# Written-out experts of four token groups beside the last sets' chains, in a one-core language-model kernel

## The chip, the cores and the metric

One core of a Trainium2 chip runs the whole program. The metric is the time of one execution on the device in microseconds (us). Five engines work in parallel, each through its own instruction queue in order, and they wait for one another on semaphores: TensorE (PE; its weight loads are shown as PEld), VectorE (DVE), ScalarE (ACT), GpSimd (POOL) and the queue that issues transfers (SyncE, SP).

## The reference

128 sequences of 128 tokens with 64 features go through three stages, in float32.

```python
h = tok_ref(...)                      # embedding, six transformer layers, layernorm
h = h + attn_ref(layernorm(h), ...)   # 4 heads; scores mixed with their transpose, 5 rounds of Sinkhorn
h = h + ffn_ref(layernorm(h), ...)    # 8 experts, the top 2 of them weighted

# attn_ref: la = log scores / tau
for _ in range(SINKHORN_ITERS):
    la = la - logsumexp(la, axis=-1, keepdims=True)
    la = la - logsumexp(la, axis=-2, keepdims=True)
# ffn_ref
probs = softmax(xt @ Wr + br); top_p, top_idx = top_k(probs, 2); weights = top_p / top_p.sum()
h = gelu(einsum('end,edh->enh', xe, W1) + b1); y = einsum('enh,ehd->end', h, W2) + b2
out = (weights[:, :, None] * take_along_axis(y_tok, top_idx)).sum(axis=1)
```

All eight experts are computed for every token, and their outputs are multiplied by gates, which are zero for the six experts that weren't picked.

## The kernel before

The program has four parts, each with its own memory: `embed`, `tower` (the six layers), `sinkhorn` and `experts`. Only the last two are touched. Activations stay in SBUF in `c.x`.

**`sinkhorn`** handles the 128 sequences in 16 sets of 8. `over_rounds` (L1163) calls, for k from -2 to 19, a `step` that is written out for each engine. A step works on several sets at once: the final layernorms of set k+2 (`average`, `variance`, `scaled`, `affine` with the letters f and a), scores, maxima and exponentials of set k+1 (`score`, `largest`, `shift`, `exp`; one of 8 units is half a head), the ten Sinkhorn products of set k (`product`, then `rows_out` on ACT, `turn` on PE, `factor` on DVE: a strictly serial ring), the weighting of the values for set k-1 (POOL `scale` twice, with powers on POOL; PE `weigh`, `back`, `turn_back`, `project_attended`; DVE `attended`, `result`), two further layernorms and the router of set k-2 (letters x and e; `turn_attended`, `route`, `router`, `high`, `low`), and the expert choice of set k-3 (`router_exp`, `probabilities`, `pick_first`, `pick_second`, `gates`), together with `turn_experts`, which lays out the experts' input `c.zt_split`. The order of the calls within `step` is the order on each engine, written by hand (PE from L1787, ACT from L1400, DVE from L1592, POOL from L1286). From k = 16 on only the last sets' later work is left: set 15's weighting, and the two layernorms and the choice of sets 14 and 15.

**`experts`** starts in a new block, after every engine has finished the one before. It transposes the gates (L1933), computes the offsets that ln_b gives through W1 (L1939), has DVE scale W1 and split it into two halves of 16 bits (L2016, L2020, L2023), writes the gates to DRAM and reads them back spread over the partitions (L1896, L1902). Then come 32 groups of 4 sequences with 8 experts each. For one expert PE does four products from W1 (L1964, here called hidden), ACT two GELUs (L2003, `gelus`), PE four products from W2 (L1976, here outputs; one in float32 counts twice in the trace), DVE one multiplication by the gates (L2049) and POOL one addition (L2070). PE does hidden of the next expert ahead of outputs of this one. Buffers between them are double. Two groups are written out, the other 30 are a loop over pairs of groups.

```python
                for x in range(EXPERTS):
                    e.tensor_scalar(w1[:, x], w1[:, x], bias[:, x, HALVES + 1:HALVES + 2], W1_UP,
                                    ALU.mult, ALU.mult).then_inc(s.w1_ready, 1)
```

The Sinkhorn kernels of even sets lie in `k_ij` and `k_ji`, those of odd sets in `c.xt`. Set 15, the last, is odd.

## Time and profile before

| what | us |
|---|---|
| median of 3 runs | 3734.91 |
| lowest and highest | 3732.04, 3737.65 |
| the profiled execution, its own time | 3734.07 |
| its span in the profile | 3732.2 |
| busy share of the span: PE, ACT, DVE, POOL | 93%, 75%, 68%, 58% |
| gate rows of one group read from DRAM, issue to landing, median | 6.2 |
| from the last Sinkhorn transposition to the first expert product | 3140.57 to 3207.53 |

The span is the time from the first to the last recorded instruction; the execution's own time is 1.9 us longer. A row of the timeline says when a group of like instructions started, how long it ran, its engine, line and operation, what it writes and reads, how many instructions it holds, and in brackets how long the engine sat idle before it and who ended that. Embedding and tower take the span to about 2349, Sinkhorn from there to 3192, and the experts the rest.

### The profile page before, as it was taken

The page shows a single profiled execution, that of the slowest core. Times are in us where ns is not written, and L with a number is a line of the kernel's source. Part 1 is how long each engine was busy: PE and PEld are TensorE (multiplying, and loading weights), DVE is VectorE, ACT ScalarE, POOL GpSimd, SP SyncE. Part 2 cuts the span into 40 slices and gives each one's busy share as a digit, 9 for nine tenths or more (in the row PEclk, how much of TensorE's full clock was granted, in tenths as well). Part 3 has the DMA queues.
Part 4 walks back from the last instruction along what each step waited for, and adds up shares of the span by engine and source line. Part 5 has one row for each costly group of instructions (what it writes and reads, how often), then busy time and mean ns, then how long its engine had stood idle before and what let it go on. Part 6 is the DMA issues. An engine that isn't in the chain of part 4 may idle for free. (4 is left out here: it accounts for less than half of the span.)

```text
span 3732.2 us, 139557 instructions
## 1 busy us (share of the span) xinstructions
PE 3470.1 (93%) x50593; PEld 2230.0 (60%) x50593; DVE 2540.5 (68%) x4872; ACT 2795.3 (75%) x6343; POOL 2174.2 (58%) x3042
## 2 busy tenths in 40 slices
PE   5999999999999999999999998499999996799999
PEld 3566656665666566656666665278888885344443
DVE  5888878888888788878888886346666764322222
ACT  2788888888888888888888887466666663466665
POOL 3777767776777677767777775135555554233333
PEclk8999999999999999999999999699999998799999
DMA  3333333333333333333333331000000000233332
GB/s 101 100 90 90 94 87 90 91 92 93 91 91 92 88 91 90 93 87 91 90 92 92 91 90 53 1 3 3 3 3 3 3 3 2 63 72 69 79 73 56
DMA packets 247585, 250.57 MB, mean 67 GB/s; under 512 B 42320, under 2 KB 242384, under 8 KB 242896
## 3 DMA queue, kind: packets, MB, share of 16 engines
q1 hardware_dynamic: 247120, 244.29, 23.6%
q8 instruction: 302, 4.95, 0.6%
q14 instruction: 163, 1.34, 0.1%
HBM read 138.81 MB, written 105.38 MB: 65 GB/s over the span
## 5 line engine op out<-in xcount | busy, mean ns | idle before, releaser
L404 DVE TENSOR_REDUCE mx<-scores 128x8 bf16<-128x1024 f32 x768 | 935.3, 1218 | 184.9 <-PE scores L838 184.5
L414 DVE TENSOR_TENSOR biased<-scores,bias 128x512 f32<-128x512 f32 x768 | 525.3, 684 | 183.0 <-PE scores L850 182.9
L594 POOL TENSOR_TENSOR rstd<-var,minus_half 128x4 f32<-128x4 f32 x384 | 395.8, 1031 | 321.5 <-DVE var L476 320.2
L677 ACT ACTIVATE prob<-scores 128x512 f32<-128x512 f32 x768 | 457.9, 596 | 142.7 <-PE scores L856 140.1
L680 ACT ACTIVATE prob<-biased 128x512 f32<-128x512 f32 x768 | 482.0, 628 | 100.9 <-DVE biased L414 95.6
L873 PE MATMUL attended<-prob,v 128*32 128x128 f32 x12288 | 486.2, 279 | 26.6 <-issue 14.6
L850 PE MATMUL scores<-neg_ident,mx 128*128 128x128 bf16 x6144 | 476.9, 221 | 15.8 <-DVE mx L404 14.1
L2003 ACT ACTIVATE m_hid<-m_bank,m_b 128x512 f32<-128x512 f32 x512 | 324.0, 683 | 204.2 <-PE m_bank L1964 204.2
L856 PE MATMUL scores<-bias,ident 128*128 128x512 f16 x1536 | 459.6, 381 | 0.0
L850 PEld LDWEIGHTS scores<-neg_ident,mx 128*128 128x128 bf16 x6144 | 360.3, 98 | 117.5 <-DVE mx L404 47.5
L873 PEld LDWEIGHTS attended<-prob,v 128*32 128x32 f32 x12288 | 292.8, 109 | 189.0 <-issue 109.9
L2070 POOL TENSOR_TENSOR m_total<-m_total,m_gated 128x256 f32<-128x256 f32 x224 | 163.3, 729 | 378.2 <-DVE m_gated L2049 378.0
L2049 DVE SCALAR_TENSOR_TENSOR m_gated<-m_bank,moe_bias_sb,m_gate_rows 128x256 f32<-128x256 f32 x224 | 108.4, 484 | 333.3 <-PE m_bank L1976 333.3
L838 PE MATMUL scores<-right,left 32*128 32x128 f16 x6144 | 304.5, 217 | 13.2 <-ACT prob L677 10.1
L838 PEld LDWEIGHTS scores<-right,left 32*128 32x128 f16 x6144 | 173.1, 93 | 212.4 <-issue 99.3
L586 POOL TENSOR_TENSOR xc<-x_sb,mean 128x256 f32<-128x256 f32 x384 | 235.0, 612 | 81.6 <-POOL mean L583 81.4
L1976 PE MATMUL m_bank<-m_hid,moe_w_sb 128*64 128x256 f32 x2048 | 277.8, 392 | 0.0
L1964 PE MATMUL m_bank<-zt_split,m_w_parts 128*128 (+1 forms) x1024 | 266.6, 383 | 6.8 <-DVE m_w_parts L2023 6.8
L596 POOL TENSOR_TENSOR z<-xc,rstd 128x256 f32<-128x256 f32 x384 | 235.2, 612 | 30.1
L883 PE MATMUL back<-ident,out_t 128*128 128x128 f32 x1536 | 244.0, 281 | 0.0
L694 ACT ACTIVATE out_t<-attended 128x512 f32<-128x512 f32 x384 | 227.3, 592 | 15.6 <-PE attended L873 14.3
L883 PEld LDWEIGHTS back<-ident,out_t 128*128 128x128 f32 x1536 | 172.6, 141 | 74.9 <-issue 37.3
(267 smaller groups left out, 6920.5 us busy)
## 6 DMA issues: line engine op xcount, KB each, us to landing
q_image<-qt SPq DMA_DIRECT2D x768, 128.0 KB
left<-q_image SPq DMA_DIRECT2D x384, 128.0 KB, 2.1
right<-q_image SPq DMA_DIRECT2D x384, 128.0 KB, 2.2
m_gate_rows<-gates_dram SPq DMA_DIRECT2D x64, 512.0 KB, 6.2
out<-x_sb SPq DMA_DIRECT2D x8, 512.0 KB, 3.8
moe_w_sb<-moe_w SPq DMA_DIRECT2D x1, 1024.0 KB, 6.6
hid<-mlp SPq DMA_DIRECT2D x1, 768.0 KB, 4.7
bias<-c_bias SPq DMA_DIRECT2D x2, 256.0 KB, 3.0
```

Source lines behind the costliest of these rows:

```text
L404: e.tensor_reduce(mx[:, 2 * (pair % 2):2 * (pair % 2) + 2, :], pairs_ps[:, pair % 2].rearrange("p h (b t) -> p h b t", t=S), AX.X, ALU.max ...
L414: e.tensor_tensor(biased[:, pair % 2, :].rearrange("p (b t) -> p b t", t=S), score_ps[2 * pair % SBANKS][:].rearrange("p (b t) -> p b t", ...
L594: e.tensor_tensor(rstd[:], var[:], c.minus_half[:, 0:GB], ALU.pow).then_inc(rooted, 1)
L677: e.activation(prob[:, 2 * pair + 1, :], score_ps[(2 * pair + 1) % SBANKS][:], ACT.Exp, scale=SCALE).then_inc(s.exped, 1)
L680: e.activation(prob[:, 2 * pair, :], biased[:, pair % 2, :], ACT.Exp, scale=SCALE).then_inc(s.exped, 1)
L838: mm = e.matmul(score_ps[h % SBANKS][:, b * S:(b + 1) * S], left[strip, par, half, b * S:(b + 1) * S], right[strip, par, half, b * S:(b + ...
L850: mm = e.matmul(score_ps[h % SBANKS][:, b * S:(b + 1) * S], mx[:, h % SBANKS, b:b + 1].broadcast_to([P, S]), c.neg_ident[:], start=False, ...
L856: mm = e.matmul(score_ps[h % SBANKS][:].rearrange("p (b t) -> p b t", t=S), c.ident16[:], mid(c.bias16[:, part, h // 2, :], GB), start=Fal ...
L873: mm = e.matmul(out_ps[QROWS * j:QROWS * (j + 1), b * S:(b + 1) * S], c.v[:, st.parity(k), b * H + h, :], prob[:, h, b * S:(b + 1) * S], s ...
L883: mm = e.transpose(back_ps[:, b * S:(b + 1) * S], out_t[:, half, b * S:(b + 1) * S], c.ident[:])
L1976: mm = e.matmul(bank[4 + par][q * D:(q + 1) * D, 0:HALF], w2[:, x, half, :], hid[:, par, half, q * HALF:(q + 1) * HALF], start=half == 0, ...
L2003: e.activation(hid[:, par, half, :], bank[2 * par + half][:], ACT.Gelu, bias=b1[:, x, half:half + 1], scale=1.0 / W1_UP).then_inc(s.gelued, 1)
```

## The change

The two functions become one, `sinkhorn_and_experts`. The blocks are joined, so no engine waits for all others between the stages. `over_rounds` ends at step 15. What steps 16 to 19 did for sets 13, 14 and 15 is written out call by call on each engine, interleaved with the experts of groups 0 to 3 (`OVERLAPPED = 4`). The other 28 groups stay in a loop whose body is as before. The experts' buffers lie in the even sets' `k_ij` and `k_ji`; their outputs use PSUM banks 6 and 7 during the interleaved part. Offsets move to step -2, the preparation of one expert's weights to the end of each of the steps 3 to 10, the first half of the gates' transposition and writing to step 15. Within a step, some calls swap places. A constant that nothing read is no longer loaded.

```diff
-            for k in range(-2, SETS + 4):
+            for k in range(-2, SETS):
                 step(k, k % 2)
...
+                write_gates(0)
+                e.wait_ge(m.stored, 16)
+                e.wait_ge(s.out_ps, G(SETS - 1))
+                for g in range(2):
+                    read_gates(g, g)
+                groups(0, STORE // GB)
+                write_gates(1)
...
+                weighting(SETS - 1, 1)
+                add_expert(0, 1, 0)
+                add_expert(0, 2, 0)
+                scale(SETS - 1, 1, u, kv, alpha)
+                add_expert(0, 3, 0)
...
+                router_exp(SETS - 3)
+                gelus(0, 0)
+                gelus(0, 1)
+                copy_experts(SETS - 3)
...
+                gelus(1, 7)
+                router_exp(SETS - 2)
+                gelus(2, 0)
+                copy_experts(SETS - 2)
...
+                gelus(2, 5)
+                router_exp(SETS - 1)
+                gelus(2, 6)
...
+                def expert_weight(x):
...
+                    if 0 <= x < EXPERTS:
+                        e.wait_ge(m.w1_ready, 3 * x + 1)
+                        e.tensor_scalar(c.moe_scaled[:], w1[:, x], moe_bias[:, x, HALVES + 1:HALVES + 2], W1_UP,
+                                        ALU.mult, ALU.mult).then_inc(m.w1_ready, 1)
+                        e.wait_ge(m.w1_ready, 3 * x + 2)
+                        e.tensor_copy(w1_parts[:, x, 0], c.moe_scaled[:]).then_inc(m.w1_ready, 1)
+                        e.wait_ge(m.w1_ready, 3 * x + 3)
+                        e.tensor_tensor(w1_parts[:, x, 1], c.moe_scaled[:], w1_parts[:, x, 0],
+                                        ALU.subtract).then_inc(m.w1_ready, 1)
...
                     first_factor(k)
+                    factor(k, 1)
                     average_first(k + 2)
-                    factor(k, 1)
                     largest(k + 1, 0, s.scored, 0, rmax, s.rmaxed)
+                    average_attended(k - 2)
                     largest(k + 1, 0, s.rowed, 1, cmax, s.cmaxed)
-                    average_attended(k - 2)
...
                     factor(k, 10)
+                    expert_weight(k - 3)
...
+                average_attended(SETS - 2)
+                probabilities(SETS - 3)
+                gate_outputs(0, 0, 0, bank[6])
+                pick_first(SETS - 3)
+                gate_outputs(0, 1, 0, bank[7])
...
                 def step(k, par):
+                    if k == -2:
+                        expert_offsets()
                     project(k + 1)
-                    turn_experts(k - 3)
                     product(k, par, 1)
                     score(k + 1, 0)
                     turn(k, 1)
+                    turn_experts(k - 3)
                     product(k, par, 2)
                     shift(k + 1, 0, rmax, s.rmaxed, 0, s.rowed)
                     weigh(k - 1, 1 - par)
                     turn(k, 2)
+                    score(k + 1, 1)
                     shift(k + 1, 0, cmax, s.cmaxed, 1, s.coled)
-                    score(k + 1, 1)
...
+                hidden(0, 5)
+                outputs(0, 4, bank[6])
+                weigh(SETS - 1, 1)
+                hidden(0, 6)
+                outputs(0, 5, bank[7])
+                back(SETS - 1)
```

On PE, at the end of the sets, the order was this (L1693 is the last `turn` of set 15, L1710 `turn_experts`, L1749 `weigh`, L1933 and L1939 the gates and offsets, L1964 hidden):

```order
L1693 MATMUL a_bank<-ident,a_rows 128x128
L1710 MATMUL a_bank<-ident,a_z 128x128 x8
L1749 MATMUL a_bank<-xt,a_valb 32x128 x32
L1759 MATMUL a_bank<-ident,a_out_t 128x128 x8
...
L1256 UNCONDITIONAL_BRANCH
L1928 UNCONDITIONAL_BRANCH
L1933 MATMUL m_bank<-ident,gates 128x128 x8
L1939 MATMUL m_bank<-moe_bias_sb,moe_w_sb 128x1 x16
L1964 MATMUL m_bank<-zt_split,m_w_parts 128x512 x8
```

In the changed kernel the same place reads as follows (L2015 is `turn`, L2207 hidden, L2222 outputs, L2032 `turn_experts`, L2077 `weigh`, L2087 `back`):

```order
L2015 MATMUL a_bank<-ident,a_rows 128x128
L2207 MATMUL a_units<-zt_split,moe_w_sb 128x512 x8
L2222 MATMUL a_bank<-a_k_ij,moe_w_sb 64x256 x4
L2032 MATMUL a_bank<-ident,a_z 128x128 x8
L2207 MATMUL a_units<-zt_split,moe_w_sb 128x512 x4
...
L2077 MATMUL a_bank<-xt,a_valb 32x128 x32
L2207 MATMUL a_units<-zt_split,moe_w_sb 128x512 x4
L2222 MATMUL a_bank<-a_k_ij,moe_w_sb 64x256 x4
L2087 MATMUL a_bank<-ident,a_out_t 128x128 x8
```

So PE goes from the last transposition straight to the experts, and set 15's steps stand between them, `weigh` behind five experts.

At the start of a step (after set k-1's last product) DVE had, with L1513 `first_factor`, L1446 to L1452 `average_first` and L1527 `factor`:

```order
L1525 COPY a_kv<-a_bank 128x32
L1483 TENSOR_REDUCE a_ptotal<-a_probs 128x8
L1484 RECIPROCAL a_ptotal<-a_ptotal 128x8
L1485 TENSOR_TENSOR a_probs<-a_probs,a_ptotal 128x64
L1513 RECIPROCAL a_ub<-a_row_sums 128x4x8
L1446 TENSOR_REDUCE a_total_f<-x_sb 128x8
L1448 TENSOR_SCALAR a_mean_f<-a_total_f 128x8
L1452 TENSOR_TENSOR a_xc_front<-x_sb,a_mean_f 128x512
L1527 RECIPROCAL a_vb<-a_bank 128x4x8
L1441 TENSOR_REDUCE a_rmax<-a_units 128x4
```

and now has, in steps 4 to 11 (L1804 to L1809 are `expert_weight`, called at the end of the step before):

```order
L1728 COPY a_kv<-a_bank 128x32
L1804 TENSOR_SCALAR moe_scaled<-moe_w_sb,moe_bias_sb 128x256
L1807 CAST moe_w_sb<-moe_scaled 128x256
L1809 TENSOR_TENSOR moe_w_sb<-moe_scaled,moe_w_sb 128x256
L1686 TENSOR_REDUCE a_ptotal<-a_probs 128x8
L1687 RECIPROCAL a_ptotal<-a_ptotal 128x8
L1688 TENSOR_TENSOR a_probs<-a_probs,a_ptotal 128x64
L1716 RECIPROCAL a_ub<-a_row_sums 128x4x8
L1730 RECIPROCAL a_vb<-a_bank 128x4x8
L1649 TENSOR_REDUCE a_total_f<-x_sb 128x8
```

Three instructions stand ahead of `first_factor`, and the three of `average_first` behind `factor` instead of ahead of it.

On ACT, the order around the second of the three `router_exp` of the end has two loads of function tables:

```order
L1579 ACTIVATE a_k_ij<-a_units,moe_b 128x512 x2
L1478 ACT_TABLE_LOAD
L1478 ACTIVATE a_probs<-a_logit 128x64
L1579 ACT_TABLE_LOAD
L1579 ACTIVATE a_k_ij<-a_units,moe_b 128x512 x2
L1510 ACTIVATE zt_split<-a_bank 128x1024
```

The same pair stands around the third. Before, the sets' work and the experts shared a single change of table, L2003's.

## Rows read from the trace of the kernel before

**Rows 1.** Stretches: length, busy PE, PEld, DVE, ACT, POOL, granted clock, DMA share, GB/s.

```profile
3012.75:3058.33 45.58, 43.89 (x967) 36.98 (x967) 31.72 (x79) 31.12 (x123) 25.37 (x19) 1.00 0.01 3
3141.00:3192.00 51.00, 17.22 (x131) 13.73 (x128) 26.63 (x92) 9.81 (x16) 25.35 (x19) 0.52 0.00 0
3240.00:3300.00 60.00, 60.00 (x368) 24.42 (x364) 15.83 (x34) 37.40 (x60) 18.36 (x26) 1.00 0.35 79
```

**Rows 2.** Chain of waits, pieces between the stages: start, length, what.

```profile
3192.18 1.94 PE m_bank L1933 x8
3194.12 6.63 PE m_bank L1939 x32
3207.53 3.60 PE m_bank L1964 x8
```

**Rows 3.** Timeline, the end of step 15 and set 15's weighting.

```profile
3140.57 0.33 PE L1693 MATMUL a_bank<-ident,a_rows 128*128 128x128 f32 x1 [0.40 <-ACT a_rows L1341]
3141.54 5.50 POOL L1281 TENSOR_TENSOR a_inv<-a_prod,a_mh 128x32 f32<-128x32 f32 x1
3148.98 3.64 PE L1749 MATMUL a_bank<-xt,a_valb 128*32 128x128 f32 x64 [7.63 <-POOL a_valb L1295]
```

**Rows 4.** Timeline, experts at their steady pace.

```profile
3212.41 1.04 PE L1964 MATMUL m_bank<-zt_split,m_w_parts 128*128 128x512 f16 x4
3213.38 1.08 PE L1976 MATMUL m_bank<-m_hid,moe_w_sb 128*64 128x256 f32 x8
3214.40 1.04 PE L1964 MATMUL m_bank<-zt_split,m_w_parts 128*128 128x512 f16 x4
3215.04 1.27 ACT L2003 ACTIVATE m_hid<-m_bank,m_b 128x512 f32<-128x512 f32 x2 [0.72 <-PE m_bank L1964]
```

**Rows 5.** Timeline, the first third of a full step.

```profile
3060.25 0.62 PE L1710 MATMUL a_bank<-ident,a_z 128*128 128x128 f16 x8
3064.56 1.95 PE L1680 MATMUL a_bank<-a_k_ji,a_vb 128*32 128x128 f32 x64 [0.46 <-DVE a_vb L1527]
3064.95 1.48 POOL L1295 TENSOR_TENSOR a_valb<-a_val,a_beta 128x128 f32<-128x128 f32 x4
3066.77 1.95 PE L1749 MATMUL a_bank<-xt,a_valb 128*32 128x128 f32 x64
```

**Rows 6.** Step -1, where the first unit's second shift waits.

```profile
2386.55 0.61 PE L1667 MATMUL a_units<-neg_ident,a_cmax 128*128 128x128 bf16 x4 [0.79 <-DVE a_cmax L1441]
```

**Rows 7.** One line's instructions: duration in ns, least, median, greatest.

```profile
L2016 DVE TENSOR_SCALAR moe_w_sb<-moe_w_sb,moe_bias_sb x8: 348/349/353, 3201.0 to 3202.8; 128x256 f32<-128x256 f32 x8
L2020 DVE CAST m_w_parts<-moe_w_sb x8: 288/289/291, 3203.1 to 3204.5; 128x256 f16<-128x256 f32 x8
L2023 DVE TENSOR_TENSOR m_w_parts<-moe_w_sb,m_w_parts x8: 420/420/421, 3204.7 to 3207.1; 128x256 f16<-128x256 f32 x8
```

**Rows 8.** Timeline, DVE beside POOL: under a memset, and under a power.

```profile
2351.46 0.97 POOL L1177 MEMSET a_vb<- 128x1024 f32 x1
2351.77 0.68 DVE L1209 TENSOR_SCALAR a_t<-a_t 128x4 f32<-128x4 f32 x1
...
3013.46 5.50 POOL L1281 TENSOR_TENSOR a_inv<-a_prod,a_mh 128x32 f32<-128x32 f32 x1
3013.98 0.63 DVE L1446 TENSOR_REDUCE a_total_f<-x_sb 128x8 f32<-128x512 f32 x1
3014.64 0.17 DVE L1448 TENSOR_SCALAR a_mean_f<-a_total_f 128x8 f32<-128x8 f32 x1
3014.84 0.69 DVE L1452 TENSOR_TENSOR a_xc_front<-x_sb,a_mean_f 128x512 f32<-128x512 f32 x1
```

**Rows 9.** Timeline, a load of ACT's table and what follows it.

```profile
2353.54 1.28 ACT L1187 ACT_TABLE_LOAD   x1 [5.98 <-DVE a_t L1215]
2354.83 0.20 ACT L1187 ACTIVATE a_cos<-a_t 128x4 f32<-128x4 f32 x1
```

**Rows 10.** Timeline, TensorE's first Sinkhorn instruction.

```profile
2376.63 1.11 PE L1737 MATMUL a_bank<-ident,a_z_front 128*128 128x128 f32 x4 [28.36 <-POOL a_z_front L1275]
```

More of the change, by code:

```diff
@@ L1066 @@
 ROUTE_STEPS = 20
+OVERLAPPED = 4
 SC = SB * D
@@ new lines, in hidden @@
+                def hidden(g, x):
+                    n, par = at(g, x), x % 2
+                    if static(n) and n == 0:
+                        e.wait_ge(m.w1_ready, 3 * EXPERTS + 1)
+                    if static(n) and n == 1:
+                        e.wait_ge(m.gates_copied, 1)
+                    for half in range(HALVES):
+                        if not static(n) or n >= 2:
+                            e.wait_ge(m.gelued, n * 2 - 3 + half)
+                        for part in range(2):
+                            mm = e.matmul(bank[2 * par + half][:], w1_parts[:, x, part, half * P:(half + 1) * P],
+                                          c.zt_split[:, ds(g * (GB * S), GB * S)],
+                                          start=part == 0, stop=part == 1)
+                        mm.then_inc(m.h_made, 1)
@@ new lines, in _ @@
+                hidden(1, 4)
+                outputs(1, 3, bank[7])
+                hidden(1, 5)
+                outputs(1, 4, bank[6])
+                route(SETS - 2)
+                hidden(1, 6)
+                outputs(1, 5, bank[7])
+                hidden(1, 7)
+                outputs(1, 6, bank[6])
+                back_early(0)
+                hidden(2, 0)
+                outputs(1, 7, bank[7])
+                turn_experts(SETS - 2)
+                hidden(2, 1)
+                outputs(2, 0, bank[6])
```

604 lines of the change are left out of this document (385 added, 219 removed).

## The prediction

> **What bounds the kernel now.** I read the page's busy shares first: TensorE is busy for 93% of the span, the next engine, ACT, for 75% (table above). Then the busy time by stretch, since the change touches the end of Sinkhorn and the start of the experts [rows 1]. The reader is to see three regimes. In a full step TensorE works 43.89 of 45.58 us, so what a reordering can win there is at most 1.7 us a step. In the 51 us of steps 16 to 19 it works 17.22, at a granted clock of 0.52, which is the lower level (1.2 GHz) nearly throughout, after gaps in which it had nothing to do. No other engine is full there either: DVE 26.6, POOL 25.4, ACT 9.8. That stretch is a chain of dependent steps for three sets. In the expert stage TensorE is busy all the time at the full clock (2.4 GHz), with ACT at 37.4 of 60 us. So there is independent TensorE-bound work on one side and an idle TensorE on the other. The chain of waits puts a serial preparation between them: gates 1.94 us, offsets 6.63 us, then DVE's weights until the first hidden at 3207.53 [rows 2].
>
> **The sum at the seam.** The last transposition of set 15 ends at 3140.90 [rows 3]. A settled pace of the experts is reached with the hidden that starts at 3212.41; the next starts at 3214.40, so one expert takes 1.99 us, 0.97 for hidden and 1.02 for outputs [rows 4]. Before, the seam takes 3212.41 - 3140.90 = 71.5 us, and in it two hidden and one outputs are done. After, the same stretch holds:
>
> - two hidden and one outputs at the full clock: 2 x 0.97 + 1.02 = 3.0 us.
> - the chains' work on TensorE, which still has to be done and now lies between experts. It is 17.2 us [rows 1], nearly all at the half clock. `weigh` takes 3.64 us there and 1.95 us in a full step [rows 3, 5], so at the full clock it is 17.2 x 1.95/3.64 = 9.2 us. I take it as fully added, since nothing hides work on the bounding engine.
> - the second half of the gates' transposition: 1.94 us for both halves at the half clock, so 0.5 us. The first half lies in step 15, beside its waits for DVE; if those waits are filled already it costs another 0.5 us.
> - the first GELU waits for a table load of 1.28 us [rows 9] behind `router_exp` of set 13. By then 0.97 us of hidden is done, and hidden of the second expert covers most of the load and of the two GELUs (1.27 us [rows 4]): 0.5 us stay open.
> - two further changes of the table and back, each 2 x 1.28 us plus an exponential of some 0.25 us, 2.8 us on ACT. Around each the order on TensorE holds, from half of hidden to the outputs that need the delayed GELUs, two hidden and a half, two outputs, a `back` and a `turn_experts` (0.55 us apart from its neighbour [rows 5]): 2.5 x 0.97 + 2 x 1.02 + 0.8 = 5.3 us, after which it wants GELUs that ACT finishes 1.3 + 2.8 + 1.3 = 5.4 us after the same point, plus hops between engines. I put 0.5 us for each, 1.0 together; bounds are nothing and the full 2.8 each.
> - other small waits of engines that run in order with inserted calls: 1 us, an allowance.
>
> Sum 15.2 us, so the seam loses 71.5 - 15.2 = **56.3 us**.
>
> Why no other queue should hold it up: 32 experts and the chain's work take some 64 + 10 = 74 us on TensorE. ACT's share is 64 GELUs (32 x 1.27 = 41 us), 9.8 us of chain work and 6.4 us of tables: 57. DVE has 32/30 of 15.8 us and 26.6: 44. POOL has 32/30 of 18.4 and 25.4: 45 [rows 1]. POOL is the one with a long single step: two powers, the first of 5.50 us [rows 3]. `weigh` was released at 3148.98, 8 us after the last transposition; in the new order five experts, about 12 us, stand ahead of it, so it is ready. During the second power, expert additions wait; DVE's multiplication may run two ahead, and TensorE gets 1.95 + 0.9 us of `weigh` and `back` in just that time. The gates' rows must be in SBUF for the first multiplication, at about 3145: their writing starts in the seventh of step 15's ten products, some 13 us before the last transposition, and one transfer of them takes 6.2 us (table above).
>
> **The sets.** `turn_experts` moves from ahead of `product(k, 1)`, where it cost 0.55 us, to ahead of `product(k, 2)`, which waits 0.46 us for DVE [rows 5]. `average_first`, 1.55 us from 3013.98 to 3014.84 + 0.69 [rows 8], now stands ahead of the first `largest`, so `shift` comes only some 0.3 us earlier than before; and then `weigh` wants the values of POOL, ready at 3066.43, 0.34 us before `weigh` started [rows 5]. So a step gains 0.3 us, in the four steps with `turn_experts` and without weights ahead (3, 12, 13, 14). In steps 4 to 11 `expert_weight` stands ahead of `first_factor`: 0.35 + 0.29 + 0.42 = 1.06 us [rows 7], against 0.55 us gained and 0.6 us that DVE was early. The balance is between a gain of 0.2 and a loss of 0.3 us; I take a loss of 0.1, that is 0.8 over eight steps. In step -1 `score` of unit 1 fills the 0.79 us for which the second `shift` waited [rows 6]: a gain of 0.8 us on a stretch that such waits pace. Offsets run on TensorE at step -2 while DVE and POOL make the first layernorms: nothing, since TensorE sat idle for 28.36 us ahead of its first instruction there [rows 10], and DVE and POOL made the two layernorms of set 0 in the second half of that; without this cover, 6.6 us. The other swaps put work that someone waits for ahead of work that nobody waits for; nothing. Together 4 x 0.3 - 0.8 + 0.8 = 1.2 us gained; bounds from 8 us lost (0.5 us in every step) to 6 us gained (`turn_experts` for nothing in 13 steps).
>
> **Total.** 56.3 + 1.2 = 57.5 us from the profiled execution's 3734.07 gives **3676.5 us**; that execution lies 0.8 us below the median of the runs, well inside their spread. Its own range runs from 3668 (no stalls, sets 6 us better) to 3690 (both changes of table open with 5.6 us, sets 8 us worse).
>
> **Rivals.**
>
> *Tables and powers show.* In the trace the instruction behind a table load starts at once, 2353.54 + 1.28 = 2354.82 [rows 9], and so the sum goes. If instead ACT or POOL falls behind and TensorE waits out each of the two table pairs (5.6 us) and one power (5.5 us), the time is 3676.5 + 11.1 - 1.0 = 3687. For it: six queues in a fixed order, and any one late call holds all behind it. The Trainium skill, "ScalarE: Activation LUTs", section "What ACT_TABLE_LOAD costs", gives about 1.28 us for the load and 1.38 us more for a drain before each. By that rule each pair would take 5.6 us on ACT and the time would be near 3682; the trace shows the 1.28 and no drain after ACT's small operations. Chance 0.11.
>
> *DVE's weights wait for POOL's power.* Each `expert_weight` falls beside the power of `scale`, 5.50 us long. A scaling of 4 elements by DVE took 0.68 us instead of 0.17 when it fell into a memset of POOL [rows 8], so the two engines do exclude each other. If the scaling or the cast waits until the power ends, `first_factor` and with it the ring start some 5 us late in 8 steps: 3676.5 + 40 = 3717. Against it: the same kind of scaling inside a power took 0.17 us [rows 8]; what speaks for it is that no cast of 256 elements stood there. The Trainium skill, "SBUF — State Buffer", section "Who interferes with whom", says that a DVE scaling or cast in its two-port mode and a GpSimd instruction lock each other out for the whole instruction. That is this rival's 3717; the memset row agrees with it, the power row does not. Chance 0.04.
>
> *The sets' new order costs.* If the later `largest` makes `shift` and `weigh` wait in every step, 0.5 us each on 15 steps and the offsets uncovered (6.6 us): 3676.5 + 7.5 + 6.6 + 1.2 = 3692. A wait of that kind would read as TensorE idle before a `shift`, released by DVE. Chance 0.04.
>
> *The change doesn't overlap.* If one wait early in the written-out order (DVE's for the gates' rows) holds until the chains are nearly over, the seam keeps most of its 51 us, and only the preparation (15.5 us) and the cold start (2 us) go: 3717. The order shows the calls interleaved and I find no such late release. Chance 0.01.
>
> *Slower: the half clock stays.* The clock in steps 16 to 19 was 0.52, with TensorE idle for two thirds of the time [rows 1]. If waits between the experts of groups 0 to 3 keep it there, hidden takes about 1.8 us (8 matmuls in 3.60 us [rows 2]), outputs 1.02 x 3.64/1.95 = 1.9 us, an expert 3.7, and with 0.3 us of the waits 4.0: 32 x 2.0 = 64 us more, and 8 us more for the chains' own work. That is 3676.5 + 72 = 3749. It decides when an expert of the overlapped part takes more than 1.99 + 57.5/32 = 3.8 us. Against it: full steps run at 1.00, TensorE then has work in hand, and in the expert stage the clock was 1.00 [rows 1]. Chance 0.04; in a quarter of it the experts stay near 3.8 us and the time comes out within 0.2% of no change.
>
> **How the numbers follow.** Forecast 0.76, rivals 0.11, 0.04, 0.04, 0.01, 0.04. The range takes the forecast's own, 3668 to 3690, and leaves out the upper rivals (0.13 in all beyond 3690) and a margin on both sides. What a measurement can tell from no change is 0.2%, 7.5 us. The last rival gives 0.03 slower by more than that and 0.01 within it; all other cases, 0.96, are faster.
>
> **What would show it.** In the changed kernel: no idle stretch on TensorE over 1 us between the end of step 15 (about 3139) and the end, and a granted clock at 1.00 there, right; at 0.5 for more than a few us, wrong. A step of 45.3 to 45.7 us. Three table loads and returns, with TensorE's waits on ACT's output near them under 1 us. The scaling and the cast of weights at 0.35 and 0.29 us, right; near 5 us, the port rival. POOL's power beside no TensorE idle. The prediction is wrong if the seam from the last transposition to the second expert's outputs plus all later waits holds more than 20 us beyond the experts' pace, or if the sets change by more than 8 us.

## The result, and the profile after

The changed kernel takes 3702.69 us (median, 3702.11 to 3703.26), the kernel before 3736.28 in the same session: ratio 0.9915, 95% interval 0.9902 to 0.9927. It is faster by 34 us, not by 57.5; its profiled execution has a span of 3700.3 us and took 3702.11, 25.6 us more than the 3676.5 I had forecast.

The busy time by stretch, after (answers to [rows 1]; columns as there). The first line is a step with weights ahead, the second one without, then the overlapped part, then plain experts:

```profile
2887.88:2935.35 47.47, 44.38 (x967) 36.98 (x967) 33.72 (x82) 31.40 (x123) 25.70 (x19) 1.00 0.01 3
2982.82:3029.48 46.66, 44.16 (x967) 36.93 (x966) 31.66 (x79) 31.39 (x123) 26.03 (x19) 1.00 0.01 3
3159.75:3230.00 70.25, 61.62 (x452) 29.54 (x450) 40.80 (x116) 48.37 (x75) 40.87 (x40) 1.00 0.21 46
3240.00:3300.00 60.00, 60.00 (x368) 24.56 (x364) 15.78 (x34) 37.37 (x61) 18.55 (x26) 1.00 0.36 84
```

The seam does what it should: TensorE is busy for 61.6 of 70.25 us at the full clock, where it was 17.2 of 51 at half. But a step, 45.58 us before [rows 1], takes 46.66 and 47.47. I cut the span at the starts of the first and the last `project` (the last belongs to step 14), read from the timeline:

| profile | first `project` | last `project` | between | last to end |
|---|---|---|---|---|
| before | 2378.43 | 3058.33 | 679.90 | 673.9 |
| after | 2377.51 | 3076.16 | 698.65 | 624.1 |

So 49.8 us are won behind the last `project`, and 18.75 lost ahead of it. The first `project` moves by several us from run to run (2371.7 to 2380.4 in all the runs below), and DVE's first average of the sets, which is at the same distance ahead of it in each of them, moves with it: this lies ahead of the change. So small differences are read from these two stretches, not from the times.

**Where the sets lose.** TensorE's waits over ten steps (view of the waits, 2500 to 2950 us; columns: who waited for whom, us in total, times, longest us). Before:

```profile
PE a_bank L1680 <- DVE a_vb L1527: 9.3, 20, 0.5
PE a_bank L1693 <- ACT a_rows L1341: 6.6, 11, 0.6
```

After:

```profile
PE a_bank L2015 <- ACT a_rows L1472: 11.8, 20, 0.6
PE a_bank L2002 <- DVE a_vb L1730: 5.3, 11, 0.5
PE a_bank L2002 <- DVE a_ub L1716: 3.4, 8, 0.4
PE a_units L1989 <- DVE a_rmax L1644: 3.4, 8, 0.4
PE a_units L1989 <- DVE a_cmax L1644: 1.8, 8, 0.2
PE a_bank L2095 <- DVE a_att L1778: 1.3, 7, 0.2
PE a_bank L2077 <- POOL a_valb L1372: 0.7, 2, 0.3
```

One kind of wait, `product` for `vb`, is halved, as I had said (`turn_experts` fills it). The wait of a `turn` for ACT's row sums comes twice a step instead of once, and five smaller ones for DVE and POOL are new. The second wait for row sums is `turn` 6. TensorE's timeline after:

```profile
3008.26 1.95 PE L2002 MATMUL a_bank<-a_k_ji,a_vb 128*32 128x128 f32 x64
3010.14 0.40 PE L1989 MATMUL a_units<-neg_ident,a_rmax 128*128 128x128 bf16 x4
3011.12 0.33 PE L2015 MATMUL a_bank<-ident,a_rows 128*128 128x128 f32 x1 [0.58 <-ACT a_rows L1472]
3011.28 1.06 PE L2111 MATMUL a_bank<-a_wv,a_zset 128*128 128x128 f32 x8
```

and the same place with `values` first (run e1):

```profile
2995.30 0.40 PE L1989 MATMUL a_units<-neg_ident,a_rmax 128*128 128x128 bf16 x4
2995.54 1.11 PE L2111 MATMUL a_bank<-a_wv,a_zset 128*128 128x128 f32 x8
2996.48 0.27 PE L2015 MATMUL a_bank<-ident,a_rows 128*128 128x128 f32 x1
```

`turn` needs the row sums that ACT copies out after `product`, and here they let it start 0.98 us after the start of `shift`. `values` takes 0.94 us and waits for nobody: it covered that hop, at the price of a `turn` that starts 1.18 us after `shift`, 0.20 later than it could. Put behind, it costs 0.75 us at the next product (30.77 us after the start of the step instead of 30.02).

**Where the overlapped part loses.** TensorE waits five times for GELUs, 8.6 us together, where I had put 2.5. Its timeline, then ACT's and DVE's:

```profile
3162.14 1.08 PE L2222 MATMUL a_bank<-a_k_ij,moe_w_sb 128*64 128x256 f32 x8 [0.67 <-ACT a_k_ij L1579]
3199.01 1.08 PE L2222 MATMUL a_bank<-a_k_ij,moe_w_sb 128*64 128x256 f32 x8 [2.85 <-ACT a_k_ij L1579]
3204.82 1.08 PE L2222 MATMUL a_bank<-a_k_ij,moe_w_sb 128*64 128x256 f32 x8 [1.07 <-ACT a_k_ij L1579]
3218.81 1.08 PE L2222 MATMUL a_bank<-a_k_ij,moe_w_sb 128*64 128x256 f32 x8 [2.62 <-ACT a_k_ij L1579]
3222.96 1.08 PE L2222 MATMUL a_bank<-a_k_ij,moe_w_sb 128*64 128x256 f32 x8 [1.38 <-ACT a_k_ij L1579]
```

```profile
3196.45 0.69 DVE L1655 TENSOR_TENSOR a_xc_back<-x_sb,a_mean_x 128x512 f32<-128x512 f32 x1 [2.16 <-POOL a_z_back L1353]
3197.17 0.63 ACT L1447 ACTIVATE a_sq_back<-a_xc_back 128x512 f32<-128x512 f32 x1 [3.45 <-DVE a_xc_back L1655]
3200.64 1.28 ACT L1478 ACT_TABLE_LOAD   x1
3201.94 0.26 ACT L1478 ACTIVATE a_probs<-a_logit 128x64 f32<-128x64 f32 x1
3202.21 1.28 ACT L1579 ACT_TABLE_LOAD   x1
3203.51 1.26 ACT L1579 ACTIVATE a_k_ij<-a_units,moe_b 128x512 f32<-128x512 f32 x2
3216.97 0.63 ACT L1529 ACTIVATE a_z<-a_z_back 128x512 f16<-128x512 f32 x1 [3.88 <-POOL a_z_back L1353]
```

The long waits are no table loads. Behind 3199.01: ACT stands at `square(x, 15)`, written ahead of the GELUs of expert 6; that waits for DVE's centred x of set 15, and DVE waits for POOL to be done with the same buffer for e of set 14. Behind 3218.81: ACT stands at `high(15)` until POOL has normalized. The two waits of 1.07 and 1.38 us are behind the table loads.

### The profile page after: what moved, and what is told of

Its sections match the earlier page's. It is cut to its first block and busy times, and to the rows that moved or that the text cites. A ratio compares the mean times of both kernels' runs of the same rounds, so it can differ in the third digit from the quotient of the medians.

```text
span 3700.3 us, 139381 instructions
## 1 busy us (share of the span) xinstructions
PE 3464.6 (94%) x50593; PEld 2222.6 (60%) x50593; DVE 2551.6 (69%) x4872; ACT 2800.7 (76%) x6347; POOL 2180.9 (59%) x3042
## 5 line engine op out<-in xcount | busy, mean ns | idle before, releaser
L873 PE MATMUL attended<-prob,v 128*32 128x128 f32 x12288 | 486.6, 279 | 25.6 <-issue 13.7
L1579 ACT ACTIVATE a_k_ij<-a_units,moe_b 128x512 f32<-128x512 f32 x512 | 323.3, 684 | 179.1 <-PE a_units L2207 179.1
L1878 DVE SCALAR_TENSOR_TENSOR a_k_ij<-a_bank,moe_bias_sb,a_k_ji 128x256 f32<-128x256 f32 x256 | 123.9, 484 | 366.3 <-PE a_bank L2222 358.9
L1399 POOL TENSOR_TENSOR a_k_ij<-a_k_ij 128x256 f32<-128x256 f32 x224 | 163.4, 730 | 342.0 <-DVE a_k_ij L1878 340.8
L2222 PE MATMUL a_bank<-a_k_ij,moe_w_sb 128*64 128x256 f32 x2048 | 277.4, 392 | 8.6 <-ACT a_k_ij L1579 8.6
L2207 PE MATMUL a_units<-zt_split,moe_w_sb 128*128 (+1 forms) x1024 | 264.8, 381 | 0.0
```

What stands on the lines that cost most here:

```text
L873: mm = e.matmul(out_ps[QROWS * j:QROWS * (j + 1), b * S:(b + 1) * S], c.v[:, st.parity(k), b * H + h, :], prob[:, h, b * S:(b + 1) * S], s ...
L2207: mm = e.matmul(bank[2 * par + half][:], w1_parts[:, x, part, half * P:(half + 1) * P], c.zt_split[:, ds(g * (GB * S), GB * S)], start=par ...
L2222: mm = e.matmul(ps[q * D:(q + 1) * D, 0:HALF], w2[:, x, half, :], hid[:, par, half, q * HALF:(q + 1) * HALF], start=half == 0, stop=half = ...
```

## The experiments

Theory at the start: the orders inside a step cost the missing time (`turn` 6, `average_experts`, the weights ahead of `first_factor`), and in the overlapped part the order of calls does. Rivals: a ring through ACT and DVE paces the step whatever TensorE's order; DVE's weights and POOL hold each other up; table loads are the cost of the overlapped part. All results (ratio to the kernel before in the same session; the two stretches as above, us):

| run | median us | ratio, 95% interval | first to last `project` | last to end |
|---|---|---|---|---|
| e1 | 3690.93 | 0.9891, 0.9875 to 0.9908 | 687.57 | 623.9 |
| e2 | 3704.59 | 0.9923, 0.9906 to 0.9939 | 700.29 | 624.7 |
| e3 | 3699.16 | 0.9919, 0.9903 to 0.9936 | 696.76 | 624.9 |
| e4 | 3685.14 | 0.9878, 0.9861 to 0.9894 | 682.99 | 624.0 |
| e5 | 3681.01 | 0.9862, 0.9846 to 0.9879 | 680.34 | 623.9 |
| e6 | 3683.99 | 0.9876, 0.9860 to 0.9893 | 678.17 | 624.7 |
| e7 | 3700.34 | 0.9918, 0.9902 to 0.9935 | 699.83 | 619.5 |
| e8 | 3680.73 | 0.9868, 0.9852 to 0.9884 | 677.87 | 623.5 |
| e9 | 3749.68 | 1.0044, 1.0027 to 1.0060 | 696.37 | 673.0 |
| e10 | 3674.46 | 0.9841, 0.9824 to 0.9857 | 676.59 | 618.5 |
| e11 | 3681.68 | 0.9864, 0.9847 to 0.9880 | 676.56 | 623.8 |
| e12 | 3696.43 | 0.9901, 0.9884 to 0.9917 | 700.45 | 618.3 |
| e13 | 3684.50 | 0.9864, 0.9848 to 0.9880 | 682.31 | 623.6 |
| e14 | 3672.37 | 0.9838, 0.9821 to 0.9854 | 676.38 | 617.3 |
| e15 | 3676.21 | 0.9847, 0.9830 to 0.9863 | 676.64 | 618.5 |

**e1, `values` first.**

```diff
-                    turn(k, 6)
-                    if k == SETS - 1:
-                        turn_gates(0)
                     values(k + 1)
+                    turn(k, 6)
+                    if k == SETS - 1:
+                        turn_gates(0)
```

> The changed kernel, with `values(k+1)` ahead of `turn(k, 6)` on TensorE again, as before the change. Theory (the order swaps inside the sets cost the missing time): TensorE waits 0.6 to 0.75 us before `turn` of iteration 6 for ACT's row sums, since nothing stands in between any more; with `values` there again product 7 comes 0.75 us earlier in each of some 14 steps: 10 us less, about 3692 us, a step without weights 45.9 us. Rival (another chain paces the step, so that the time is only waited elsewhere): 3702, unchanged.

The step without weights takes 45.64 us, 1.03 less, and the sets 11.1 less. That is more than the 0.75: the wait for `cmax`, 0.22 us in eight steps above, is gone too, though nothing of DVE was touched. It was a follow-on of the late `turn`. In the changed kernel, in the step that starts at 2982.82 (L1680 is the last instruction of `pick_second`, L1353 a normalization):

```profile
3015.84 1.11 DVE L1680 TENSOR_TENSOR a_both<-a_equal,a_rank 128x64 f32<-128x64 f32 x1
3015.82 1.04 POOL L1353 TENSOR_TENSOR a_z_front<-a_xc_front,a_rstd_a 128x512 f32<-128x512 f32 x1
3017.73 0.40 PE L1989 MATMUL a_units<-neg_ident,a_cmax 128*128 128x128 bf16 x4 [0.22 <-DVE a_cmax L1644]
```

and in e1:

```profile
3000.68 0.22 DVE L1680 TENSOR_TENSOR a_both<-a_equal,a_rank 128x64 f32<-128x64 f32 x1
```

The delay pushes DVE's small instruction beside POOL's normalization, where it takes 1.11 us instead of 0.22; `largest` stands behind it, the shift waits for its `cmax`, and the product after it is 1.03 us late instead of 0.75. This is so in every trace: in the six with a late `turn` 6 (the changed kernel, e2, e3, e7, e9, e12) the instruction takes 1.10 or 1.11 us in each of steps 3 to 13 and the shift waits 0.21 to 0.23; in the eleven other traces it takes 0.22 or 0.23 and nobody waits.

**e2, `average_experts` first.**

```diff
-                    largest(k + 1, 6, s.scored, 0, rmax, s.rmaxed)
                     average_experts(k - 2)
+                    largest(k + 1, 6, s.scored, 0, rmax, s.rmaxed)
```

> The changed kernel, with DVE's `average_experts` ahead of `largest(k+1, 6)` (rows) again. Theory (order swaps cost): the shift of unit 5 no longer waits 0.22 us for cmax; 0.28 us less in some 14 steps, 4 us, about 3698.5 us. Rival (the wait only moves to the rmax of unit 6): 3702, unchanged.

My theory falls here: the sets are 1.6 us slower, the wait for `cmax` stays (1.7 us in eight times), a step is 0.14 us longer. This swap of the change is right; I had blamed it for what e1 removes.

**e3, weights and `average_first` in the gap; e4, e1 to e3 together.**

```diff
                     first_factor(k)
+                    expert_weight(k - 4)
+                    average_first(k + 2)
                     factor(k, 1)
-                    average_first(k + 2)
...
                     factor(k, 10)
-                    expert_weight(k - 3)
```

> The changed kernel, with DVE's `expert_weight` behind `first_factor` and `average_first` behind that, both ahead of `factor(k, 1)`, where DVE stands idle for 3.40 us in the changed kernel (2.6 us of work go there). Theory (DVE is late where its work stands ahead of something that TensorE waits for): the 0.8 us of each of the eight steps with weights go (6.5 us), and POOL's value scaling takes 1.48 instead of 1.82 us since no DVE average runs beside it, so `weigh` comes 0.3 us earlier in some 14 steps (4 us): about 3692 us; the step of 47.47 us and that of 46.66 us become equal, at 46.3. Rival (weights slow POOL's long power or the scaling beside it through the shared port, wherever they stand): the steps with weights stay 0.8 us longer than the others, about 3698 to 3702 us.

> All three of these edits together. Theory: the three delays lie behind one another in a step, so the gains add up: 10 + 4 + 10.5 = 24.5 us, about 3678 us, each step near 45.2 us, and the last transposition of set 15 near 3137 us. Rival (a ring of ACT and DVE paces the step at about 45.6 us whatever TensorE's order): no step under 45.6 us and about 3684 us.

e3: all steps are alike, but at 47.00 us: 0.46 less with weights, 0.34 more without. `weigh` now waits 0.64 us for POOL's scaled values. e4 gives 45.95 a step, so neither the 45.2 of its theory nor the 45.6 of its rival. Its wait for POOL at `weigh` is that of e3, 6.3 us in ten steps. So one of the two moved pieces costs something; e5 moves the weights alone.

**e5, the weights in the gap alone** (with e1's order).

```diff
                     first_factor(k)
+                    expert_weight(k - 4)
                     factor(k, 1)
                     average_first(k + 2)
...
                     factor(k, 10)
-                    expert_weight(k - 3)
```

> The run with `values` ahead of `turn` 6, and `expert_weight` behind `first_factor`, with `average_first` left behind `factor(k, 1)` as in the change. The first four runs gave steps of 46.43 us with weights and 45.64 us without (values first), and 45.95 us for all with `average_first` in the gap too. Theory (weights cost 0.8 us only by standing ahead of `first_factor`; it was `average_first`, moved with them, that cost 0.3 us): all steps 45.64 us, eight steps 0.8 us shorter, 6.4 us less than values first alone: about 3684 us. Rival (weights in the gap stretch POOL's power or value scaling beside them): 45.95 us for the steps with weights.

As the theory said: 45.64 us in every step, and the waits for `ub`, `rmax` and `att` are gone (ten steps again):

```profile
PE a_bank L2014 <- ACT a_rows L1472: 6.6, 11, 0.6
PE a_bank L2001 <- DVE a_vb L1730: 5.3, 11, 0.5
PE a_bank L2076 <- POOL a_valb L1372: 3.4, 10, 0.3
```

DVE's timeline shows why it is free: after the weights it is idle for 2.99 us.

```profile
2740.40 0.36 DVE L1716 RECIPROCAL a_ub<-a_row_sums 128x32 f32<-128x32 f32 x1
2740.67 0.26 DVE L1804 TENSOR_SCALAR moe_scaled<-moe_w_sb,moe_bias_sb 128x256 f32<-128x256 f32 x1
2740.96 0.29 DVE L1807 CAST moe_w_sb<-moe_scaled 128x256 f16<-128x256 f32 x1
2741.29 0.42 DVE L1809 TENSOR_TENSOR moe_w_sb<-moe_scaled,moe_w_sb 128x256 f16<-128x256 f32 x1
2744.71 0.36 DVE L1730 RECIPROCAL a_vb<-a_bank 128x32 f32<-128x32 f32 x1 [2.99 <-PE a_bank L2014]
```

The sets take 680.34 us, nearly as before the change (679.90): of the 18.75 us lost, e1 gives back 11.1 and the weights' place 7.2. Step -1 blurs the split. Neither edit touches anything in it, yet it took 43.55 us in e1's profile and 41.95 and 42.04 in those of the changed kernel and of e5. Without it `turn` 6 is worth 12.7 us and the weights' place 5.7, and steps 0 to 13 still take 638.3 us where they took 636.4 before.

**e6, `score` ahead of `weigh`** (on top of e5).

```diff
+                    score(k + 1, 1)
                     weigh(k - 1, 1 - par)
                     turn(k, 2)
-                    score(k + 1, 1)
                     shift(k + 1, 0, cmax, s.cmaxed, 1, s.coled)
```

> As the run before (values first, weights in the gap), and TensorE's `score(k+1, 1)` ahead of `weigh(k-1)` instead of behind `turn(k, 2)`. Theory: `weigh` waits 0.34 us for POOL's values, since its power ends at a fixed 6.6 us after the step's start and the scaling takes 1.82 us; 1.1 us of score fills that wait, and `shift` follows `turn`; 0.34 to 0.44 us less per step, 45.2 to 45.3 us, 6 us in all: about 3678 us. Rival (the wait comes back at the end of the ring, at `product` 10 or the last `turn`): 45.64 us, no gain.

The rival, nearly: 45.58 us. The wait for POOL goes and a wait of 0.23 us for DVE comes at the next `product`.

**e8, nothing of DVE's beside POOL's scaling** (e1's and e3's edits, with `average_attended` back behind `largest`). The expectation speaks of all three edits of e4; e2's, which had cost 0.14 us a step, is not in this kernel.

```diff
-                    average_attended(k - 2)
                     largest(k + 1, 0, s.rowed, 1, cmax, s.cmaxed)
+                    average_attended(k - 2)
```

> All three edits of the fourth run with `average_attended` behind `largest(k+1, 0)` (columns) again, as before the change. Theory (POOL's scaling of the values took 1.48 us before and 1.82 to 1.93 us after because a DVE tensor-tensor operation of `average_first` or `average_attended` runs beside it): with neither beside it 1.48 us again, `weigh` 8.15 us after the start of the step instead of 8.60, and a step of 45.5 us. Rival (the scaling is stretched by the reduction of `largest`, which ran beside it before too, or by something else): 1.8 to 1.9 us, `weigh` at 8.6 and 45.95 us.

The step is 45.52 us and `weigh` starts 8.15 us into it, 0.44 earlier than in e4, which is the whole difference of the steps (0.43). The scaling of the values, over a like stretch, 48 instructions each (view of the groups: busy us, mean ns of one), before the change, after it, and here:

```profile
L1295 POOL TENSOR_TENSOR a_valb<-a_val,a_beta 128x128 f32<-128x128 f32 x48 | 17.8, 402 | 0.9
L1372 POOL TENSOR_TENSOR a_valb<-a_val,a_beta 128x128 f32<-128x128 f32 x48 | 22.8, 504 | 0.9
L1372 POOL TENSOR_TENSOR a_valb<-a_val,a_beta 128x128 f32<-128x128 f32 x48 | 17.8, 403 | 0.9
```

The mean of 504 hides that three of the four instructions of a step keep their 0.40 us and one takes 0.74 or 0.85. The slowdown is mutual. In the changed kernel, where DVE's averaging falls beside it, both are longer (0.32 for 0.17 us, 0.84 for 0.69, 1.93 for 1.48 for the four):

```profile
2752.18 0.32 DVE L1651 TENSOR_SCALAR a_mean_f<-a_total_f 128x8 f32<-128x8 f32 x1
2752.53 0.84 DVE L1655 TENSOR_TENSOR a_xc_front<-x_sb,a_mean_f 128x512 f32<-128x512 f32 x1
2752.07 1.93 POOL L1372 TENSOR_TENSOR a_valb<-a_val,a_beta 128x128 f32<-128x128 f32 x4
```

**e9, the kernel before with `turn` 6 first and nothing else.**

```diff
-                    values(k + 1)
                     turn(k, 6)
+                    values(k + 1)
```

> The kernel before the change with one thing of it alone: on TensorE `turn(k, 6)` ahead of `values(k+1)`. Theory (this swap alone is the largest part of what the sets lost, and needs nothing else of the change): a step of 46.6 to 46.8 us instead of 45.59, TensorE waiting 0.6 us for ACT's row sums before `turn` 6; 14 to 16 us more in all, about 1.004 of the time before. Rival (the swap costs only together with the change's other orders): 45.6 us a step, ratio 1.000.

A step of 46.77 us, the sets 16.5 us longer, ratio 1.0044. The waits over ten steps are those of before plus two, `cmax` among them:

```profile
PE a_bank L1693 <- ACT a_rows L1341: 11.9, 20, 0.6
PE a_bank L1680 <- DVE a_vb L1527: 9.4, 20, 0.5
PE a_units L1667 <- DVE a_cmax L1441: 1.8, 8, 0.2
```

**e13, every old order inside a step**, weights in the gap, overlapped part as changed. Beside e5's two edits:

```diff
                     project(k + 1)
+                    turn_experts(k - 3)
                     product(k, par, 1)
...
                     turn(k, 1)
-                    turn_experts(k - 3)
                     product(k, par, 2)
...
```

and so on for the swaps on DVE and ACT in the diff above.

> The changed kernel with every order of calls inside a step as before the change (TensorE, DVE and ACT), `expert_weight` behind `first_factor`, and the overlapped part untouched. Theory (the sets' loss is `turn` 6 ahead of `values` and the weights' place, and the change's other swaps, `turn_experts` among them, give nothing): 45.59 us a step and 680 us from the first projection to the last, 624 us from there on: about 3683 us. Rival (the other swaps gained what I had put for them, 0.3 us a step and 0.8 at the start, and it is hidden in the sum): 4 to 6 us slower than values first with the weights in the gap, 685 us for the sets, about 3687.

682.31 us for the sets: the full steps take 45.59 us and three of them 46.01, in which `turn_back` waits 0.27 us for DVE. In a full step the other swaps give next to nothing (45.64 in e5, `turn_experts` included). The 2 us between the two runs lie in step -1, 44.32 us here and 42.04 in e5. It takes 43.46 to 44.35 us in the three traces with the old order on TensorE and 41.95 to 43.55 in the fourteen with the new one: a gain of 1 to 2 us there is likely, but traces with the same order differ by as much.

**e7, another order in the overlapped part** (sets as changed). DVE and ACT:

```diff
                 variance("e", SETS - 2)
-                average_attended(SETS - 1)
                 gate_outputs(1, 4, 1, bank[6])
-                variance("x", SETS - 1)
+                average_attended(SETS - 1)
                 gate_outputs(1, 5, 1, bank[7])
                 router(SETS - 2)
+                variance("x", SETS - 1)
...
                 gelus(1, 5)
-                square("x", SETS - 1)
                 gelus(1, 6)
                 high(SETS - 2)
+                square("x", SETS - 1)
```

and on DVE `average_experts(15)` ahead of `pick_first(14)`, `variance(e, 15)` ahead of `pick_second(14)`.

> The changed kernel with its sets untouched and three places of the overlapped part in another order: DVE's `average_attended(15)` behind `gate_outputs(1, 4)` and `variance(x, 15)` behind `router(14)`; ACT's `square(x, 15)` and `high(14)` behind `gelus(1, 6)`; DVE's `average_experts(15)` ahead of `pick_first(14)` and `variance(e, 15)` ahead of `pick_second(14)`, so that POOL normalizes set 15 earlier and `high(15)` finds it done. Theory (of the 8.6 us that TensorE waits for GELUs between groups 0 and 3, 2.85 and 2.62 are this order of calls behind the buffers that x and e share): both waits go, 5.5 us less, about 3697 us; 3.1 us stay around the table loads. Rival (ACT with its table loads is simply late there, 1.3 + 2.8 us per pair): the waits move to the GELUs behind the tables and under 1.5 us are gained.

Both long waits are gone and 4.6 of the 5.5 us are won; 0.98 comes back before `back_early(0)` (for `router(14)`) and 0.37 before `turn_experts(14)`. The time shows 2.4 us of it, since this run's sets were 1.2 us longer and it started later; the stretch tells.

**e12, e7 without the exponentials of sets 14 and 15.** The kernel leaves the exponential of these two sets out and has a copy in its place, so its output is not the reference's.

```diff
+                static_last = lambda k: isinstance(k, int) and k >= SETS - 2
...
-                        e.activation(probs[:], logit[:], ACT.Exp).then_inc(s.p_exped, 1)
+                        e.activation(probs[:], logit[:], ACT.Copy if static_last(k) else ACT.Exp).then_inc(s.p_exped, 1)
```

> The seventh run (the changed kernel's sets, the overlapped part in the other order) with a copy in place of the exponential for the routers of sets 14 and 15, so that ACT changes no table between GELUs after the first; the exponential of these two sets is left out. Theory (what is left of TensorE's waits there is the tables): the waits of 1.21 and 0.59 us go, 1.8 us, 617.7 us from the last projection to the end instead of 619.5. Rival (the waits are of the order of calls and stay without tables): 619.5 us.

The waits of 1.21 and 0.59 us are gone, and one of 0.81 us for POOL comes: 1.2 us for four table loads.

**e10, e8's sets and e7's overlapped part.**

> The eighth run's sets (values first, weights and `average_first` in the gap, `average_attended` behind `largest`) with the seventh run's order of the overlapped part. Theory: the two lie behind one another, so from the first projection to the last 678 us as in the eighth run, and from there to the end 619.5 us as in the seventh (624 in the others); with a start at 2373 to 2379 us a span of 3671 to 3677 and a time of about 3676. Rival (an earlier end of the sets makes the overlapped part wait more): 624 us from the last projection on, about 3680.

676.6 and 618.5 us, as the theory said: the gains add up. 3674.46 us, ratio 0.9841.

**e11, one change of tables for both exponentials; e14, the same with the gates' transposition later.**

```diff
-                router_exp(SETS - 2)
                 gelus(2, 0)
...
                 gelus(2, 5)
+                router_exp(SETS - 2)
                 router_exp(SETS - 1)
...
                 outputs(3, 5, bank[7])
                 back_early(2)
+                turn_gates(1)
```

(e11 has `turn_gates(1)` behind `outputs(3, 3)` and `back_early(2)` behind `outputs(3, 5)`.)

> As the run before, with the exponentials of sets 14 and 15 directly behind one another (set 15's logits and probabilities in two halves of the dead `rows`), so that ACT loads its tables twice less; `router(14)` goes ahead of `average_attended(15)` on DVE, the picks of both sets and the gates' second transposition come later. Theory (each pair of table loads between GELUs costs TensorE 0.6 to 1.4 us): one wait instead of two, and no waits for `router(14)` and `low(14)` (1.35 us in the seventh run): 617.5 us from the last projection to the end, 2 us less than the run before. Rival (DVE's picks, now in a bunch, delay the gated products): 619.5 us or more.

> The eleventh run with the gates' second transposition behind `outputs(3, 5)` and `back_early(2)`, in bank 5, copied by ACT ahead of `gelus(3, 7)`. Theory (the eleventh run lost 4.33 us to this transposition, which waited for DVE's last gates, and the merged tables had won some 2 us): the wait goes, 3 to 5 us more than nothing: 619.5 us from the last projection to the end or less, down to 618; about 3674 us. Rival (DVE, which is one after the other there, delays the gated products themselves): 621 to 624 us.

The rival is right for e11: it is 5.3 us slower than e10, mostly by one wait, since DVE's picks for both sets now end late:

```profile
3210.69 1.12 PE L2135 MATMUL a_bank<-ident,gates 128*128 128x128 f32 x4 [4.33 <-DVE gates L1713]
```

Behind it TensorE's clock had fallen: the granted clock was 0.50 from 3210 to 3214, and the next hidden and outputs took 1.91 and 1.98 us instead of 1.04 and 1.08. With the transposition later (e14), the waits left in the overlapped part behind 3155 are of 1.04, 0.58 and 0.54 us, for ACT, POOL and ACT.

617.3 us, 1.2 less than e10. At 3672.37 us e14 has the lowest time of all, 30 us below the changed kernel (ratio to the kernel before 0.9838 against 0.9915); against e10 the difference is inside the intervals.

**e15, e10 with `router(14)` earlier.**

```diff
                 gate_outputs(1, 4, 1, bank[6])
+                router(SETS - 2)
                 average_attended(SETS - 1)
                 gate_outputs(1, 5, 1, bank[7])
-                router(SETS - 2)
+                low(SETS - 2)
                 variance("x", SETS - 1)
```

> The tenth run with DVE's `router(14)` ahead of `average_attended(15)` and `low(14)` behind `gate_outputs(1, 5)`. Theory (the waits of 0.99 us before `back_early(0)` and 0.38 us before `turn_experts(14)` are the order of DVE's calls, since `average_attended(15)` waits 1.7 us for POOL ahead of them): both go, and part comes back at the table load 3 us later, where ACT is then the late one: 617.5 us from the last projection to the end instead of 618.5; about 3673 us. Rival (ACT is the late engine throughout): 618.5 us, the 1.4 us waited at the table load instead.

The rival is right: the waits for DVE go and come back, to 0.1 us, as waits for GELUs (1.05 and 1.65 us, where e10 has 1.20). At that place ACT is late whatever DVE does.

## Why the prediction was wrong

The forecast was a gain of 57.5 us, 1.2 in the sets and 56.3 at the seam. Measured from trace to trace: the last transposition of set 15 starts at 3159.42 instead of 3140.57, a loss of 18.85 where I had a gain of 1.2, 20.05 off; from its end to the end of the program 540.55 us instead of 591.3, a gain of 50.75, 5.55 off. Together the 25.6 us.

- **The step that failed:** "The other swaps put work that someone waits for ahead of work that nobody waits for; nothing." For `turn` 6 and `values` the premise is true and the conclusion false. What nobody waits for was the cover of the hop from `product` over ACT to `turn`; the trace of before shows no wait there just because it was covered. e1 and e9 show its price from both sides: 1.03 and 1.18 us in each settled step, 11.1 and 16.5 us in the sets. 0.75 us of it is the uncovered hop; most of the rest is an instruction of DVE that the delay puts beside one of POOL's (e1). I had asked of every edit what it releases sooner, not what the moved piece had been hiding.
- **The weights** were mis-sized: I had put a loss of 0.1 us a step, 0.8 in all, and it was 0.8 a step, some 6 to 7 us in all (e5). I counted once the slack that DVE had (0.55 + 0.6 us), against one waiter. But the delay of 1.06 us met TensorE at three places in turn: 0.43 at the first `product`, 0.42 at the first `shift`, 0.19 at `turn_back`. `average_first`, moved behind `factor(k, 1)`, had taken the slack ahead of the `shift`.
- **`turn_experts`**: the 0.3 us a step did not come. TensorE is 0.56 us earlier up to `product` 2, and then `weigh` starts 8.48 us into the step, 8.44 before: POOL's values, which I had ready 0.34 us ahead, were stretched from 1.48 to 1.82 us by DVE's averaging, moved beside them (e8). Step -1 was 1.5 us shorter where I had put 0.8, but its length differs by that much between traces with the same order (e13). The 1.2 us of the sum was also one step short: step 15 too has `turn_experts` and no weights ahead.
- **The rival on the sets' new order** had the right stage and the wrong wait: I described TensorE idle before a `shift`, released by DVE, and that is 5.2 us of ten steps' waits; as much again is before a `turn`, released by ACT, and it is worth the most (e1). Its chance, 0.04, was far too small for five rows of swaps that I had not followed one by one.
- **Small waits of the overlapped part**: 8.6 us against 0.5 + 1.0 + 1.0 allowed. The first table load was right (0.67 for 0.5). The two pairs took 1.07 and 1.38 for 0.5 each. The allowance of 1 us for "inserted calls" was 5.5 us: two calls of ACT placed ahead of GELUs that TensorE needs, each waiting for a chain through DVE and POOL. e7 wins 4.6 of them by order alone.
- **Right:** the seam's mechanism; the clock, 1.00 throughout 3095 to 3690, so the slow rival fell; the offsets hidden at step -2 (TensorE sits idle for 6.77 us behind them, until the first transposition); experts at the same pace; no wait for the gates' rows (DVE's first multiplication, at 3163.38, waits 1.25 us for TensorE's outputs). The weights beside POOL's power are not locked out. In the changed kernel they take 0.34, 0.29 and 0.43 us, but only the last of the three stands inside the power there. In e5 all three do, with the power at 5.50 us, as in its steps without weights (all eight; min, median, max in ns):

```profile
L1804 DVE TENSOR_SCALAR moe_scaled<-moe_w_sb,moe_bias_sb x8: 253/254/255, 2603.7 to 2923.2; 128x256 f32<-128x256 f32 x8
L1807 DVE CAST moe_w_sb<-moe_scaled x8: 293/293/294, 2604.0 to 2923.5; 128x256 f16<-128x256 f32 x8
L1809 DVE TENSOR_TENSOR moe_w_sb<-moe_scaled,moe_w_sb x8: 424/425/426, 2604.3 to 2923.9; 128x256 f16<-128x256 f32 x8
```

- A pair of table loads takes 2.87 us of ACT (3200.64 to 3203.51), as in the sum. The drain that the Trainium skill, "ScalarE: Activation LUTs", section "What ACT_TABLE_LOAD costs", would add to each does not show: the second load starts 0.27 us after the start of an exponential of 0.26 us.

What stays open: how much of step -1 is the order and how much differs from run to run; and the last 0.13 us of the 1.18 in e9.

## What to carry to other kernels

A gap that the trace does not show may be one that is covered. Before moving a piece on the bounding engine, read what stands on both sides of it: if its new neighbours are the two ends of a hop through another engine, most of its length is what the hop now costs, in every turn of the loop (here 0.75 of 0.94 us in each settled step). Then ask what the delay moves on the other engines: it can put one of their instructions beside another that slows it (here 0.28 us more). Put optional work of a feeding engine where the trace shows that engine idle for longer than the work takes, not at the end of the loop body, and count each later place at which a delay meets the bounding engine. In an order written out by hand, a call that waits for a chain of other engines belongs behind the calls whose inputs are there.

## What the hardware showed that I had not expected

- POOL's tensor-tensor operations and DVE's hold each other up: one of the four value scalings takes 0.74 or 0.85 us instead of 0.40 (e8), and DVE's centring 0.84 instead of 0.69. Which of the two pays hangs on a few ns. In the three long steps of e13 POOL's normalization starts 0.012 or 0.013 us ahead of an instruction of DVE's `pick_first`, and that takes 1.11 us instead of 0.22. In its eight other steps with picks the two start within 0.006 us of each other, DVE's keeps its 0.22, the step is 0.42 us shorter and `turn_back` waits for nobody.
- DVE's reductions of `largest` beside the same scaling, and DVE's weights inside POOL's power of 5.5 us, cost nothing on either side. But the second power of a step takes 5.79 us instead of 5.43 where DVE's centring of 0.69 us has started 0.19 us ahead of it (e5).
- A wait of the same length need not do the same to the clock. After 2.85 us the changed kernel ran on at 1.08 us for `outputs`; in e13, after 2.84 us at the same place, it took 1.97 and the following `hidden` 1.49, and the granted clock of 3182 to 3190 was 0.79 (another such wait there, of 2.62 us, was followed by outputs of 1.87 us, where the changed kernel's had 1.08):

```profile
3184.49 1.97 PE L2220 MATMUL a_bank<-a_k_ij,moe_w_sb 128*64 128x256 f32 x8 [2.84 <-ACT a_k_ij L1579]
3186.40 0.69 PE L2230 MATMUL a_bank<-ident,a_k_ij 128*128 128x128 f32 x2
3186.88 1.49 PE L2205 MATMUL a_units<-zt_split,moe_w_sb 128*128 128x512 f16 x4
```
